# One attention kernel: value products taken per head in 64-column matmuls, and the finished rows of both heads kept side by side

### Which function is being tuned?

```python
scores = jnp.einsum('bhqd,bhkd->bhqk', q, k) / jnp.sqrt(jnp.float32(dk))
p_ = jax.nn.softmax(jnp.where(mask, scores, -1e+32), axis=-1) * mask
distcum = jnp.cumsum(p_, axis=-1)
disttotal = p_.sum(-1, keepdims=True)
dist = jax.lax.stop_gradient(jnp.sqrt(jnp.clip((disttotal - distcum) * pos, 0.0)))
total_effect = jnp.clip(jnp.exp(dist * gamma), 1e-05, 100000.0)
scores = jnp.where(mask, scores * total_effect, -1e+32)
p = jax.nn.softmax(scores, axis=-1)
p = p.at[:, :, 0, :].set(0.0)
out = jnp.einsum('bhqk,bhkd->bhqd', p, v)
```

### What does the change do?

The products with the values are taken for each head by itself: two matmuls of 64 columns against 9 value columns in place of one of 128 against 18. The four 32-partition strips of `op` now hold two key blocks times two heads (before: four key blocks). A unit takes 64 columns of `op` instead of 128, so eight units fill the bank; the copy to `ot`, the turning back into rows and the keeping in `o` come twice a step instead of four times. The rows of both heads then lie side by side on 64 partitions, and one copy keeps them instead of two. The DRAM tensor between the phases, the stores into it and the loads from it change their layout to match (four loads of a batch instead of two).

```diff
@@ -43,7 +43,7 @@
 
 TILES = [(u, j, min(4, n - j)) for u, n in enumerate(BLOCKS) for j in range(0, n, 4)]
 NT = len(TILES)
-NQ = NU // 4
+NQ = NU // 8
 
 
 MAX, EXP, SCAN, FAR, CLIP = 1, 1, 2, 2, 3
@@ -85,7 +85,7 @@
 
 def rows_bank(q):
 
-    return (tiles_of((4 * q + 5) % NU)[-1] + 1) % 2
+    return (tiles_of((8 * q + 9) % NU)[-1] + 1) % 2
 
 
 def alone(eng, sem):
@@ -544,7 +544,7 @@
         negmax, rtot, most, max2 = (sb(n, [P, 2, NU]) for n in ("negmax", "rtot", "most", "max2"))
         pt = [sb(f"pt{i}", [P, 512]) for i in range(NPT)]
         ot = [sb(f"ot{i}", [P, 512]) for i in range(2)]
-        o = sb("o", [P, 2, NB, VW])
+        o = sb("o", [R, G, 2, NB, VW])
 
         s1 = [c.enter_context(nc.psum_tensor(f"s1_{i}", [P, max(WIDTH[i::2])], F32)) for i in range(2)]
         s2 = c.enter_context(nc.psum_tensor("s2", [P, T], F32))
@@ -626,31 +626,33 @@
             pe.wait_ge(sem("exp2"), m.n * NT + k + 1)
             if k == 0:
                 pe.wait_ge(sem(f"v_loaded{m.p}"), m.turn * 16 + 16)
-            if j0 == 0 and u % 4 == 0 and (u > 0 or not first(m)):
-                pe.wait_ge(sem("ot"), m.n * NQ + u // 4)
+            if j0 == 0 and u % 8 == 0 and (u > 0 or not first(m)):
+                pe.wait_ge(sem("ot"), m.n * NQ + u // 8)
             for i in range(n):
                 j = j0 + i
-                last = pe.matmul(op[32 * i:32 * i + G * VW, (u % 4) * P:(u % 4 + 1) * P],
-                                 vals[m.p][:, j, :], pt[k % NPT][:, i * P:(i + 1) * P], start=j0 == 0, stop=j + 4 >= BLOCKS[u])
+                for g in range(G):
+                    to = 32 * (j % 2 * G + g)
+                    last = pe.matmul(op[to:to + VW, u % 8 * R:(u % 8 + 1) * R], vals[m.p][:, j, g * VW:(g + 1) * VW],
+                                     pt[k % NPT][:, i * P + g * R:i * P + (g + 1) * R], start=j < 2, stop=j + 2 >= BLOCKS[u])
             last.then_inc(sem("products"), 1)
 
         def pe_rows(pe, m, q, read):
 
             pe.wait_ge(sem("ot"), m.n * NQ + q + 1)
             pe.wait_ge(sem("exp2"), m.n * NT + read)
-            quad = sorted(UNITS[4 * q:4 * q + 4])
-            for i in range(4):
-                u = 4 * q + i
-                to = quad.index(UNITS[u]) * G * VW
-                last = pe.matmul(tp[rows_bank(q)][:, to:to + G * VW], ot[q % 2][:, i * P:(i + 1) * P],
-                                 fold[:, min(4, BLOCKS[u]) - 1, :], start=True, stop=True)
+            places = sorted(UNITS[8 * q:8 * q + 8], key=lambda qb: (qb % 2, qb))
+            done = tp[rows_bank(q)][0:R, 0:8 * G * VW].rearrange("p (g i w) -> p i g w", g=G, i=8)
+            for i in range(8):
+                u = 8 * q + i
+                last = pe.matmul(done[:, places.index(UNITS[u])], ot[q % 2][:, i * R:(i + 1) * R],
+                                 fold[:, min(2, BLOCKS[u]) - 1, :], start=True, stop=True)
             last.then_inc(sem("rows"), 1)
 
         def pe_transposes(pe, m, before, u):
 
             pe.wait_ge(sem("shifted"), m.n * NU + u + 1)
-            if u % 4 == 2 and (u > 2 or not first(m)):
-                pe.wait_ge(sem("o"), m.n * NQ + u // 4)
+            if u % 8 == 2 and (u > 2 or not first(m)):
+                pe.wait_ge(sem("o"), m.n * NQ + u // 8)
             for k in tiles_of(u):
                 _, j0, n = TILES[k]
                 if not first(m) or k > 1:
@@ -677,9 +679,9 @@
                     for k in range(NT - TILES_BEHIND, NT):
                         pe_values(pe, before, k)
                 m, u = at(i, c, s, ROWS)
-                if m and u % 4 == 3:
+                if m and u % 8 == 7:
                     following, v = at(i, c, s, SUM)
-                    pe_rows(pe, m, u // 4, tiles_of(v)[-1] if v > u else NT + tiles_of(v)[-1] if following else NT)
+                    pe_rows(pe, m, u // 8, tiles_of(v)[-1] if v > u else NT + tiles_of(v)[-1] if following else NT)
                 front, v = at(i, c, s, 0)
                 if front:
                     pe_front(pe, front, v)
@@ -729,22 +731,20 @@
                     dve.tensor_tensor_reduce(out=span(m, u), in0=span(m, u), in1=s2[:, 0:WIDTH[u]], scale=1.0, scalar=-3.4e38,
                                              op0=ALU.mult, op1=ALU.max, accum_out=max2[:, m.p, u:u + 1]).then_inc(sem("weighted"), 1)
                 m, u = at(i, c, s, OUT)
-                if m and u % 4 == 3:
+                if m and u % 8 == 7:
 
                     dve.wait_ge(sem("products"), m.n * NT + tiles_of(u)[-1] + 1)
-                    dve.tensor_copy(ot[u // 4 % 2][:], op[:]).then_inc(sem("ot"), 1)
+                    dve.tensor_copy(ot[u // 8 % 2][:], op[:]).then_inc(sem("ot"), 1)
                 m, u = at(i, c, s, KEEP)
-                if m and u % 4 == 3:
-
-                    q = u // 4
+                if m and u % 8 == 7:
+
+                    q = u // 8
                     dve.wait_ge(sem("rows"), m.n * NQ + q + 1)
                     if q == 0:
                         dve.wait_ge(sem("o_stored"), m.n * 16 + 1)
-                    done = tp[rows_bank(q)][:, 0:4 * G * VW].rearrange("p (n a w) -> p a n w", n=2, a=2)
-                    for g in range(G):
-                        rows = slice(g * R, (g + 1) * R)
-                        last = dve.tensor_copy(o[rows, :, q:NB - q:NB - 1 - 2 * q, :], done[rows, :, :, g * VW:(g + 1) * VW])
-                    last.then_inc(sem("o"), 1)
+                    kept = o[:].rearrange("p g a n w -> p (g a n w)").rearrange("p (r i c) -> p r i c", r=4, i=4)
+                    done = tp[rows_bank(q)][0:R, 0:8 * G * VW].rearrange("p (r i c) -> p r i c", r=4, i=2)
+                    dve.tensor_copy(kept[:, :, 0:4:3, :] if q == 0 else kept[:, :, 1:3, :], done).then_inc(sem("o"), 1)
                 m, u = at(i, c, s, MAX)
                 if m:
                     dve.wait_ge(sem("scores1"), m.n * NU + u + 1)
@@ -811,7 +811,7 @@
             if before:
                 sp.wait_ge(sem("o"), before.n * NQ + NQ)
                 alone(sp, sem)
-                sp.dma_start(st["o"][DS(before.n, 1)].rearrange("a p w -> (a p) w"), o[:].rearrange("p a n w -> p (a n w)")).then_inc(sem("o_stored"), 16)
+                sp.dma_start(st["o"][DS(before.n, 1)].rearrange("a p w -> (a p) w"), o[:].rearrange("p g a n w -> p (g a n w)")).then_inc(sem("o_stored"), 16)
 
         def steps(eng, step):
 
@@ -939,8 +939,9 @@
                 sp.wait_ge(sem("att"), f * 2)
                 alone(sp, sem)
             for i in range(2):
-                sp.dma_start(os_[ROWS[i]].rearrange("p g n d -> p g (n d)"),
-                             st["o"][DS(f * HP, HP), :, i * NB * VW:(i + 1) * NB * VW].rearrange("s (g p) w -> p (s g) w", g=G)).then_inc(sem("o_loaded"), 16)
+                for g in range(G):
+                    sp.dma_start(os_[ROWS[i]].rearrange("p (s g) n d -> p s g (n d)", g=G)[:, :, g, :],
+                                 st["o"][DS(f * HP, HP)].rearrange("s p (g a c) -> p s g a c", g=G, a=2)[:, :, g, i, :]).then_inc(sem("o_loaded"), 16)
 
         def load_h1(sp, b):
             if not isinstance(b, int) or b > 0:
@@ -997,7 +998,7 @@
                 scale(dve, h2[:].rearrange("p j h d -> p h j d"), b, 0, sem("h2"))
             if f is not None:
 
-                dve.wait_ge(sem("o_loaded"), f * 32 + 32)
+                dve.wait_ge(sem("o_loaded"), f * 64 + 64)
                 dve.reciprocal(rden[:], os_[:, :, :, DK]).then_inc(sem("rden"), 1)
                 dve.wait_ge(sem("rden"), f * 2 + 1)
                 dve.tensor_scalar(rden[:, :, 0], rden[:, :, 0], w["rowmask"], None, ALU.mult).then_inc(sem("rden"), 1)
@@ -1213,7 +1214,7 @@
         "h1": nc.dram_tensor("tok_columns", [B, D, T], F32).ap(),
         "v": nc.dram_tensor("value_rows", [NSTEP, P, NB, G * VW], F32).ap(),
         "qk": nc.dram_tensor("qk_parts", [B * H * DK, 2, NPART, T], BF16).ap(),
-        "o": nc.dram_tensor("attended_rows", [NSTEP, P, G * NB * VW], F32).ap(),
+        "o": nc.dram_tensor("attended_rows", [NSTEP, R, G * 2 * NB * VW], F32).ap(),
     }
     with ExitStack() as c:
         hold = {
@@ -1223,7 +1224,7 @@
             "pos": c.enter_context(nc.sbuf_tensor("pos", [P, T], F32)),
             "gam": c.enter_context(nc.sbuf_tensor("gam", [P, HP], F32)),
             "par": c.enter_context(nc.sbuf_tensor("par", [P, 2, HP], F32)),
-            "fold": c.enter_context(nc.sbuf_tensor("fold", [P, 4, G * VW], F32)),
+            "fold": c.enter_context(nc.sbuf_tensor("fold", [P, 2, G * VW], F32)),
             "channel": c.enter_context(nc.sbuf_tensor("channel", [P, sum(width for _, width in CHANNEL)], F32)),
             "channel_loaded": c.enter_context(nc.semaphore("channel_loaded")),
         }
@@ -1313,8 +1314,8 @@
         "c_ident": np.eye(P, dtype=f),
         "c_mask": np.where(np.arange(P)[None, :] > r % R, f(MASKED), f(0)).astype(f),
         "c_pos": np.maximum(r % R + T - R - x, 0).astype(f),
```

(4 more changed lines are left out.)

### Where does the old version spend its time?

One profiled execution on the slowest core, in us unless ns is written; L12 is line 12 of the kernel. 1 busy time (PEld: TensorE's weight loads), 2 busy tenths in 40 slices (PEclk: granted clock), 3 DMA queues, 4 the chain that ended last, 5 costly groups with the idle time before them and its releaser, 6 DMA issues. The chain is left out here.

```text
span 4035.8 us, 99389 instructions
## 1 busy us (share of the span) xinstructions
PE 3431.4 (85%) x31424; PEld 1788.1 (44%) x31424; DVE 3542.7 (88%) x6695; ACT 3289.7 (82%) x4919; POOL 2814.4 (70%) x3124
## 2 busy tenths in 40 slices
PE   6888838888888888888888888888888888888798
PEld 2333314444444444444444444444444444444443
DVE  4767759999999999999999999999999999998566
ACT  1222239999999999999999999999999999998344
POOL 0011038888888988888889888888888888887000
PEclk9999969999999999999999999999999999999899
DMA  3222210000000000000000000000000000000121
GB/s 101 56 59 64 57 38 16 17 17 16 17 16 17 16 17 16 17 18 16 19 18 19 17 17 17 16 17 16 17 16 17 16 17 16 17 16 10 45 49 38
DMA packets 98540, 103.35 MB, mean 26 GB/s; under 512 B 42432, under 2 KB 67392, under 8 KB 97472
## 3 DMA queue, kind: packets, MB, share of 16 engines
q1 hardware_dynamic: 97984, 96.66, 8.7%
HBM read 66.22 MB, written 30.41 MB: 24 GB/s over the span
## 5 line engine op out<-in xcount | busy, mean ns | idle before, releaser
L786 POOL TENSOR_TENSOR xe<-xe,pos 128x1024 f32<-128x1024 f32 (+15 forms) x1024 | 1321.6, 1291 | 118.4 <-DVE xe L760 113.6
L760 DVE TENSOR_TENSOR_SCAN xe<-s,zero 128x1024 f32<-128x1024 f32 (+15 forms) x1024 | 1309.8, 1279 | 3.2 <-ACT s L717 1.3
L606 PE MATMUL s<-ks,qs 96*64 96x512 bf16 (+7 forms) x6144 | 864.4, 340 | 404.4 <-DVE max L729 248.4
L781 POOL TENSOR_SCALAR xe<-xe,most 128x1024 f32<-128x1024 f32 (+15 forms) x1024 | 732.4, 715 | 290.4 <-DVE most L765 289.5
L712 ACT ACTIVATE xe<-xe,tiny,rtot 128x1025 f32<-128x1025 f32 (+15 forms) x1024 | 827.8, 886 | 0.0
L698 ACT ACTIVATE pt<-tp 128x512 f32<-128x512 f32 (+3 forms) x1536 | 749.4, 539 | 72.6 <-PE tp L660 58.9
L717 ACT ACTIVATE s<-s,negmax 128x1024 f32<-128x1024 f32 (+15 forms) x1024 | 746.4, 729 | 73.9 <-DVE negmax L751 72.0
L751 DVE TENSOR_REDUCE negmax<-s 128x1 f32<-128x1024 f32 (+15 forms) x1024 | 736.6, 719 | 66.1 <-PE s L608 57.7
L660 PE MATMUL tp<-ident,xe 128*128 128x128 f32 x4608 | 786.8, 282 | 0.0
L729 DVE CUSTOM_DVE_ANT_0 xe<-xe,s 128x1024 f32<-128x1024 f32 (+15 forms) x1024 | 720.5, 704 | 59.3 <-ACT xe L707 50.8
L775 POOL TENSOR_SCALAR xe<-xe,max 128x1024 f32<-128x1024 f32 (+15 forms) x1024 | 737.6, 720 | 40.6 <-DVE max L729 40.4
(11 more groups left out here) (143 smaller groups left out, 2787.0 us busy)
## 6 DMA issues: line engine op xcount, KB each, us to landing
qs<-qk_parts SPq DMA_DIRECT2D x384, 48.0 KB
ks<-qk_parts SPq DMA_DIRECT2D x384, 48.0 KB
qk_parts<-part SPq DMA_DIRECT2D x96, 128.0 KB, 2.3
xT<-in_xT SPq DMA_DIRECT2D x32, 256.0 KB, 3.9
value_rows<-va SPq DMA_DIRECT2D x64, 72.0 KB, 1.6
vals<-value_rows SPq DMA_DIRECT2D x64, 72.0 KB, 2.7
attended_rows<-o SPq DMA_DIRECT2D x64, 72.0 KB, 1.6
os<-attended_rows SPq DMA_DIRECT2D x32, 144.0 KB, 3.0
```

The lines of the kernel that those rows point to most:

```text
L606: pe.matmul(dst[g * R:(g + 1) * R, lo:hi], qs[m.p][g][:, q:q + R], ks[m.p][g][:, lo:hi], start=True, stop=hi < w)
L760: dve.tensor_tensor_scan(behind(m, u)[:, ::-1], s1[u % 2][:, 0:WIDTH[u]][:, ::-1], zero[:, 0:1].to_broadcast([P, WIDTH[u]]), 0.0, ALU.add, ...
L781: pool.tensor_scalar(span(m, u), span(m, u), most[:, m.p, COLUMN[u]:COLUMN[u] + 1], 0.0, ALU.min, ALU.max).then_inc(sem("clipped"), 1)
L786: pool.tensor_tensor(span(m, u), span(m, u), pos[:, T - WIDTH[u]:T], ALU.mult).then_inc(sem("far"), 1)
```

### How fast was the old version?

| | before |
|---|---|
| median of 3 runs | 4041.26 us (4037.25 to 4048.73) |
| the profiled execution | 4037.86 us, span 4035.8 us |
| PE busy | 3431.4 us (85%), 31424 matmuls |
| DVE busy | 3542.7 us (88%), 6695 instructions |
| ACT busy | 3289.7 us (82%), 4919 instructions |
| POOL busy | 2814.4 us (70%) |
| granted PE clock over the span | 0.959 of full speed |

### Did it help?

Change in run time: +0.34%.

The changed kernel takes 4056.44 us (median; 4045.22 to 4068.68) against 4043.18 us for the kernel before (4035.26 to 4055.09), 20 runs of each: a ratio of 1.0034, 95% interval 1.0024 to 1.0044. It is slower by a third of a per cent. The profiled execution has a span of 4053.6 us.

A forecast was written before the change was run, and what follows sets the result against it. ACT, nearly full, bounds the attention steps; DVE's saving can shorten a step by at most 1.9 us, 119 us in all (3922 us). Some six tenths, 72 us in 64 steps, gives 3969 us, range 3925 to 4035.

The forecast's parts named there:

- ACT's idle time of 1.9 us a step goes back mainly to DVE, and six tenths of it can be won.: 64 attention steps: ACT idles 1.9 us a step, waiting mainly for DVE; about 1.1 us a step won, 72 us.
- DVE loses 2.3 us a step.: DVE, attention step: two of four 685 ns copies go, 1.4 us; two 64x144 copies replace eight of 191 ns, 0.9 us.
- The value matmuls add nothing and the turning back gives about 2 us a step.: PE, attention step: value matmuls double from 144 to 288 at half the columns, adding nothing; turning back saves about 2 us.
- The strongest way to a slower kernel: each value matmul costs 43 ns whatever its columns.: PE: 144 more matmuls add 6.2 us a step, step 1 us longer, about 4105 us; chance of slower 0.12.
- the 72 us forecast: Saving over the 64 attention steps, about 1.1 us a step, some six tenths of ACT's idle time.

### Why was the prediction wrong?

It forecast 3969 us, faster by about 1.8%; the kernel became slower by 0.34%.

The main cause of the outcome is a place in PE's program, not the work that the change removes. The 64 attention steps run in a loop of four steps a turn, and PE's instructions arrive by DMA in blocks of 256. The value products in twice as many matmuls lengthened PE's program and moved the start of the attention loop from 116 to 8 instructions ahead of the end of such a block; after each of the loop's 14 taken branches PE, which stands for some 3.5 us there in either kernel, then stands a second time, for 1.3 to 2.5 us, until the next block is there. With 148 instructions put ahead of the loop and nothing else altered, the changed kernel took 4008.73 us instead of 4056.44; the kernel before, moved to the bad place by 108 instructions, took 4073.08 instead of 4044.08. The change itself, with the loop at the place where it was before, is 0.9% faster (ratio 0.9910, interval 0.9893 to 0.9927); the place costs 47.7 us and outweighs it. The prediction had no term for this.

- *ACT's idle time of 1.9 us a step goes back mainly to DVE, and six tenths of it can be won.* This step failed. The mean of 1.9 us hid that ACT idled 5.1 us in the step with the loop's branch and 0.2 to 1.3 us in the others, which already ran at 47.9 us with ACT busy for 47.2. Cutting DVE's busy time by 1.6 us a step in the kernel before gained nothing (ratio 1.0008), though PE's granted clock fell with it from 0.97 to 0.95; a loop body of twelve steps in place of four, ten taken branches fewer, saved 63 us.
- *DVE loses 2.3 us a step.* The two kinds of copies came out as forecast (685 ns, and 297 for the forecast 300), but DVE's busy time fell by only 1.55 us a step, 46.8 to 45.2. Records of neighbouring DVE instructions overlap: without the part that lies under the record ahead, the copies took 3.65 us a step before and 1.73 after, a saving of 1.9 us and not 2.3, and by the same count the other lines took 0.4 us more.
- *The value matmuls add nothing and the turning back gives about 2 us a step.* Right: 10.0 to 9.2 us and 4.3 to 2.2 us a step on PE. It bought little by itself: the kernel before with its DVE work and its turning back cut by like amounts took 4039.19 us, ratio 0.9984.
- *The strongest way to a slower kernel: each value matmul costs 43 ns whatever its columns.* It did not happen: 16 of the new ones took 0.41 us, as eight of the old did, and PE's busy time per step fell by 2.4 us. The kernel came out slower by a different way.

What the change gains at equal place, 35 us, is half of the 72 us forecast, and its source is not settled; of the 28.5 us between the profiled executions of these two kernels, 6.2 lie behind the loop, where the mixture of experts runs. Making DVE's copies twice and more inside the changed kernel, 1.3 us a step of its busy time, cost 80 us, more than the whole gain, while taking 1.6 us from the kernel before gained nothing.

The Trainium skill has the mechanism in "Runtime: NRT & Kernel Launch", section "Instruction fetch mechanics": an engine's instructions are refilled in 16 KiB blocks of 256, and a taken branch whose target is not in the two blocks at hand waits for a DMA fetch. This case's trace agrees: packets of 16384 bytes, and 3.3 to 4.2 us of PE's branch in each turn, ending 1.3 to 1.5 us after such a packet has landed. The page also says that crossing a block boundary is mostly hidden; the runs agree 116 instructions behind a branch and not 8 behind it, where crossing cost 1.3 to 2.7 us.

### What carries over to other kernels?

Split a steady mean by step before reading room from it: here most of the idle time sat at a loop's branch, where a lighter DVE did not win it and a longer loop body did. When a change adds or removes instructions on an engine that runs a loop, compare where the loop starts within that engine's instruction blocks, and look behind each branch for idle time put down to "issue". Before judging a change of under a per cent, measure it once with the loop at its old place.

### What did the runs show of the hardware?

A taken branch of the attention loop costs more than the 3.5 us that PE stands there: ten fewer saved 6.3 us each. Of the four compute engines PE alone stands: its branch records last 3.3 to 4.2 us, those of DVE, ACT and POOL in the same loop 0.04 to 0.07 us, and PE's own in the token mixer's loop, which has 267 PE instructions a turn and not thousands, 0.21 to 0.23 us in the kernel before.

Behind the branch PE also runs at a lower clock; how much of the 6.3 us this makes is not shown. In the 10 us from the branch the granted clock was 0.67 in the kernel before, and 0.53 in the changed one, close to the lower of its two levels, 1.2 GHz, where PE stood twice; over 50 us it was 0.90 and 0.80, and 0.88 in the changed kernel with 148 instructions ahead of its loop, where the second stop is gone. The windows view of the changed kernel (the value ahead of the last two is the clock):

```profile
1690.40:1700.40 10.00, 4.04 (x33) 1.81 (x34) 3.43 (x8) 4.91 (x8) 5.04 (x6) 0.53 0.03 7
1690.40:1740.40 50.00, 38.03 (x474) 20.89 (x474) 37.84 (x72) 40.65 (x62) 36.15 (x41) 0.80 0.04 13
```

The mean record of ACT's instructions grew by 40 ns in the changed kernel (from 537 to 577 for the exponential into `pt`, with the same operands), while ACT's busy time per step did not: these records overlap, and the mean of one is not its price.
